# Project x before the token mixing, accumulate the up projection in PSUM, take the row neighbours by SBUF transfers, and use whole fp32 products ahead of the first pair

## The edit

- The down projection takes x instead of x1. `project` forms u = x @ down_w from the transposed x that is loaded anyway; then `mix_projected` forms zT = u^T A^T, where A = p/count + I is made in place by VectorE (`soft`). The turns of x1 and their copies are gone.
- The mixing product gives x1 = A x in PSUM, and the up projection is added to it there (`start=False`); VectorE reads x1 + norm bias (`base`) and, after the addition, x1 + z @ up_w + up bias (`moments`) from PSUM. Before, VectorE added x1 into `xt` and GpSimd made both sums with the biases.
- In the steps, the row neighbours come by SBUF-to-SBUF transfers (`shift_rows`, six for a sequence), and VectorE adds them in two operations (`add_rows`); the split product with `lap` is gone there.
- In the opening, every product of the front is a plain fp32 product with no splits; it has an order of its own on each engine. The first step's weight splits are shared out otherwise (tiles 0 and 1 ahead of it, not 0 to 2), and weight transfers are issued earlier.
- For the first 4 tiles of a step VectorE copies `h_hi` from the gelu's output, which ScalarE then computes once instead of twice. At the end of a step VectorE splits xT after the two halves of x3T instead of before them.

The core of the diff (semaphores, tables of slots and the order of the loads are cut):

```diff
-STEADY = dict(pen=0, hid=0, score=1, split_x=(3, 5), pt=(3, 5), pool=(4, 6), turn=(5, 7), down=(6, 8),
-              up=(7, 9), norm=(8, 10), x2=(9, 11), hi2=(10, 12), lo2=(11, 13), lap=(12, 14), split_xT=15,
...
+STEADY = dict(split_x=(1, 3), u=(2, 5), pt=(4, 6), pool=(5, 7), up=(7, 9), norm=(8, 10), q=(9, 11), react=(11, 13),
+              mix=(12, 14))
+HI_FROM = 4
...
@@ sync
+            def shift_rows(s, j):
+                sp.wait_ge(x2_made, 2 * s + j + 1)
+                for dst, to, source, n in ((above[j], 1, 0, MANY), (above[j], MANY + 1, MANY, P - 1 - MANY), (above[j], 0, 1, 1),
+                                           (below[j], 0, 1, MANY), (below[j], MANY, MANY + 1, P - 1 - MANY),
+                                           (below[j], P - 1, P - 2, 1)):
+                    sp.dma_start(dst[to:to + n, :], xt[source:source + n, j, :]).then_inc(shifted[j], 16)
...
@@ scalar
+            def hidden(p, t):
...
+                if t >= HI_FROM:
+                    act.wait_ge(out_done, n - 1)
+                    act.activation(h_hi[:, t % 2, :], h_slot(t), ACT.Gelu, bias=b1_sb[:, t:t + 1]).then_inc(hi_by_act, 1)
+                    act.wait_ge(hi_by_act, (HC - HI_FROM) * p + t - HI_FROM + 1)
+                act.activation(h_slot(t), h_slot(t), ACT.Gelu, bias=b1_sb[:, t:t + 1]).then_inc(gelu_made, 1)
...
@@ vector
+            def hidden(p, t):
...
+                if t < HI_FROM:
+                    dve.tensor_copy(h_hi[:, t % 2, :], h_slot(t)).then_inc(hi_by_dve, 1)
+                    dve.wait_ge(hi_by_dve, HI_FROM * p + t + 1)
+                dve.tensor_tensor(h_lo[:, t % 2, :], h_slot(t), h_hi[:, t % 2, :].bitcast(F32),
+                                  ALU.subtract).then_inc(h_lo_made, 1)
...
+            def soft(s):
...
+                for j in range(2):
+                    dve.scalar_tensor_tensor(prob[:, j, :], prob[:, j, :], rden[:, j:j + 1], ident[:, :],
+                                             ALU.mult, ALU.add).then_inc(soft_made, 1)
...
+            def add_rows(s, j):
+                k = 2 * s + j
+                dve.wait_ge(shifted[j], 96 * s)
+                dve.scalar_tensor_tensor(x3[:, j, :], above[j], zy[:, bass.ds(k, 1)], x3[:, j, :],
+                                         ALU.mult, ALU.add).then_inc(rows_made, 1)
...
+                dve.scalar_tensor_tensor(x3[:, j, :], below[j], zy[:, bass.ds(k, 1)], x3[:, j, :],
+                                         ALU.mult, ALU.add).then_inc(x3_made, 1)
...
                 for j in range(2 if front else 0):
...
+                    split_turned(s, j)
+                if more:
+                    dve.wait_ge(xT_hi_made, s)
+                    dve.tensor_tensor(xT_lo, xT_v, xT_hi.bitcast(F32), ALU.subtract).then_inc(xT_lo_made, 1)
...
@@ tensor
+            def project(s, j, dst):
                 for c in range(DC):
-                    last = pe.transpose(dst[:, c, :], src[:, c * P:(c + 1) * P], ident[:, :])
...
+                    last = pe.matmul(dst, xT_v[:, c, j * P:(j + 1) * P], adapter(2 * s + j)[0][:, c, :],
+                                     start=(c == 0), stop=(c == DC - 1))
+                last.then_inc(u_done, 1)
...
+            def mix_projected(s, j, dst):
+                pe.wait_ge(at_made, 2 * s + j + 1)
+                pe.wait_ge(u_copied, 2 * s + j + 1)
+                pe.matmul(dst, th_of(j), prob[:, j, :], start=True, stop=True).then_inc(zT_done, 1)
...
-                        pe.matmul(wide_of(j, mlp), lap[:, :], wide_hi[j], start=True, stop=False)
...
-                        pe.matmul(wide_of(j, mlp), lap[:, :], wide_lo[j], start=False, stop=True).then_inc(lap_done, 1)
...
+            def opening():
...
+                for j in range(2):
+                    mix_projected(0, j, zT_of[j])
+                    pe.wait_ge(x_in, 16)
+                    pe.matmul(x1_of[j], prob[:, j, :], xt[:, j, :], start=True, stop=True).then_inc(pool_done, 1)
+                for j in range(2):
...
+                    pe.matmul(x1_of[j], th_of(j), adapter(j)[1], start=False, stop=True,
+                              skip_group_check=True).then_inc(up_done, 1)
...
+                    pe.matmul(acc[j][:, :], lap, xt[:, j, :], start=True, stop=True).then_inc(lap_done, 1)
...
```

More of the change, by code:

```diff
@@ L144, in build @@
         b2_sb = sb("b2_sb", [P, SH])
+        lap = b2_sb[:, 0:P]
+        pt_i = b2_sb[:, P:P + NSEQ].bitcast(I32)
+        rows = b2_sb[:, P + NSEQ:P + NSEQ + 2]
         th = sb("th", [P, TOK])
@@ L315, in step @@
+            def step(p, front):
                 s = p + 1
-                at = STEADY if mlp else OPENING
                 more = front and not (isinstance(s, int) and s == NPAIR - 1)
-                if mlp:
-                    es = [index(1, 2 * p + j) for j in range(2)]
-                if mlp and front:
+                first = isinstance(p, int) and p == 0
+                es = [index(1, 2 * p + j) for j in range(2)]
+                if front:
                     es_next = [index(1, 2 * s + j) for j in range(2)]
-                if front:
@@ L325, in step @@
                     e2 = index(0, 2 * s + 2)
-                first = isinstance(p, int) and p == 0
-                for t in range(HC if mlp else OPENING_SLOTS):
-                    if mlp and t == 1 and not first:
+                for t in range(HC):
+                    if t == 1 and not first:
                         store(p - 1)
-                    if mlp and experts_at(t, LOAD_EXPERTS):
+                    if experts_at(t, LOAD_EXPERTS):
                         ahead, c = experts_at(t, LOAD_EXPERTS)
@@ L352, in step @@
[L352 to L363, removed]
-                sp.dma_start(xT_v[:, half_c, :], xT[half_rows, 0:TOK].rearrange("(c p) n -> p c n", p=P)).then_inc(hid_in[h], 16)
@@ L386, in _ @@
+                    if more:
+                        load_front(t, s + 1, 0, e2, 1)
+                    if more and t == LOADS["xT"]:
+                        load_xT(s + 1)
+                    for j in range(2 if front else 0):
+                        if t == LOADS["shift"][j]:
+                            shift_rows(s, j)
+                    if more and t == LOADS["x"]:
+                        load_x_after(s + 1)
+            opening()
+            step(0, True)
             with nc.sync.Fori(1, NPAIR - 2) as p:
-                step(p, True, True)
@@ L459, in _, with masks @@
-            step(-1, True, False)
-            step(0, True, True)
+            def masks():
+                fill(ident[:, :], 0.0)
+                fill(after[:, :], 0.0)
+                fill(before[:, :], 0.0)
+                fill(half[:, :], -0.5)
+                fill(lap, 0.0)
+                pool.wait_ge(masks_made, 5)
+                mark(ident[:, :], 1.0, 0, 1, -1, ALU.not_equal)
+                mark(after[:, :], 1.0, 0, 1, -1, ALU.is_ge)
+                mark(before[:, :], 1.0, 0, -1, 1, ALU.is_ge)
+                mark(lap, 1.0, -1, 1, -1, ALU.not_equal)
+                pool.wait_ge(masks_made, 9)
+                mark(lap, 1.0, 1, 1, -1, ALU.not_equal)
+                pool.wait_ge(masks_made, 10)
+                mark(lap[:, 0:1], 2.0, -1, 1, 0, ALU.not_equal, 1)
+                mark(lap[:, P - 1:P], 2.0, -(P - 2), 1, 0, ALU.not_equal, 1)
@@ new lines, in step @@
+            def step(p, front):
+                for t in range(HC):
+                    if t == RES_AT:
+                        residual(p)
+                    for j in range(2 if front else 0):
+                        if t == STEADY["up"][j]:
+                            root(p + 1, j)
+                        if t == STEADY["norm"][j]:
+                            neighbours(p + 1, j)
+            masks()
+            root(0, 0)
+            root(0, 1)
+            neighbours(0, 0)
+            neighbours(0, 1)
@@ L478, in step @@
+            def step(p, front):
                 s = p + 1
-                at = STEADY if mlp else OPENING
                 more = front and not (isinstance(s, int) and s == NPAIR - 1)
                 first = isinstance(p, int) and p == 0
-                for t in range(HC if mlp else OPENING_SLOTS):
-                    if mlp:
-                        n = HC * p + t
-                        act.wait_ge(h_done, n + 1)
-                        if not (first and t < 2):
-                            act.wait_ge(out_done, n - 1)
-                        act.activation(h_hi[:, t % 2, :], h_slot(t), ACT.Gelu, bias=b1_sb[:, t:t + 1]).then_inc(h_hi_made, 1)
-                        act.wait_ge(h_hi_made, n + 1)
-                        act.activation(h_slot(t), h_slot(t), ACT.Gelu, bias=b1_sb[:, t:t + 1]).then_inc(gelu_made, 1)
+                for t in range(HC):
+                    hidden(p, t)
@@ L545, in step @@
[L545 to L554 removed]
+                    if front and t == 0:
+                        attention_in(s)
@@ L555, in step @@
+                    if first and t + 3 < HC:
+                        split_weights_hi(t + 3)
```

(128 more changed lines are left out.)

797 lines of the change are left out of this document (373 added, 424 removed).

## What the kernel has to compute

```python
# L0: attention pooling over tokens, with a mask by the sequence's type
s   = tanh(x @ W1 + b1) @ v                        # 128 scores
p   = softmax(where(mask, s, -1e30), axis=-1)      # 128 x 128
x1  = x + (p @ x) / count
# L1: an adapter (one of 8 sets of weights, by the sequence), with a layer norm
z   = relu(x1 @ down_w + down_b)                   # 512 -> 128
y   = x1 + z @ up_w + up_b                         # 128 -> 512
x2  = x1 + layernorm(y) * g + b
# L2: a stencil over features and tokens (edges reflect)
x3  = x2 + zX*lap_features(x2) + zY*lap_tokens(x2) + zR*x2*(1 - x2)
# L3: a two-layer net; 384 outputs shared, 128 by the sequence's expert
h   = gelu(x3 @ W1 + b1)                           # 512 -> 2048
out = x3 + concat(h @ W2 + b2, h @ We[e] + be[e])
```

## Where the time went without the edit

| what | value |
|---|---|
| time, median of 3 runs (lowest to highest) | 926.7 us (925.13 to 928.01) |
| the profiled execution: its own time, its span | 924.42 us, 922.6 us |
| busy: TensorE, VectorE, ScalarE, GpSimd | 889.0 us (96%), 588.7 us (64%), 523.4 us (57%), 195.7 us (21%) |
| first product of the hidden layer | at 42.0 us |
| stage 174 to 228 us: TensorE busy, VectorE busy, granted clock | 54.00 us, 34.93 us, 1.00 |
| stage 0 to 62 us: TensorE busy, VectorE busy, granted clock | 36.35 us, 41.36 us, 0.75 |
| stage 62 to 120 us: TensorE busy, VectorE busy, granted clock | 53.59 us, 50.50 us, 1.00 |

### Its profile

The page is one execution under the profiler, slowest core; times in us unless marked ns, Lnnn a source line. Parts: engine busy times, 40 slices in busy tenths (PEclk is TensorE's granted clock), DMA queues, the critical chain, the costliest instruction groups (busy, mean ns, idle before and its releaser), DMA issues.

```text
span 922.6 us, 19032 instructions
## 1 busy us (share of the span) xinstructions
PE 889.0 (96%) x5624; PEld 800.1 (87%) x5624; DVE 588.7 (64%) x1274; ACT 523.4 (57%) x1080; POOL 195.7 (21%) x210
## 2 busy tenths in 40 slices
PE   5499999999999999999999999999999999999998
PEld 3288799989999999998999999999999999999997
DVE  4969847576574766657576674757657475665721
ACT  2477555656456565655656555565655656565532
POOL 3312131221303122121221312122130312212110
PEclk8589999999999999999999999999999999999999
DMA  8919335262343425334352533525244352633100
GB/s 238 330 59 258 98 87 160 69 163 94 99 154 97 138 85 156 94 90 155 96 148 85 144 118 85 159 81 158 91 108 153 85 154 69 165 96 94 60 14 23
DMA packets 139144, 110.92 MB, mean 120 GB/s; under 512 B 13556, under 2 KB 114548, under 8 KB 139124
## 3 DMA queue, kind: packets, MB, share of 16 engines
q1 hardware_dynamic: 138832, 110.66, 41.4%
q10 hardware_dynamic: 292, 0.03, 0.0%
HBM read 102.26 MB, written 8.39 MB: 120 GB/s over the span
## 4 chain that ended last, share of the span: by engine, by line
PE 91%; DVE 5%; issue 1%; ACT 1%; DMA 1%; POOL 0%; SPq 0%; DVEq 0%; ACTq 0%
PE h_ps L803 38%; PE acc L820 37%; PE small L897 3%; PE turn L828 2%; PE sc L855 2%; PE wide L835 2%; PE wide L837 2%; PE wide L839 1%; DVE w2e_lo L623 1%; PE sc L862 1%; PE wide L918 1%; PE wide L916 1%; PE wide L828 1%; PE sc L870 1%; DMA xT_raw<-in_xT 1%
## 5 line engine op out<-in xcount | busy, mean ns | idle before, releaser
L488 ACT ACTIVATE h_hi<-h_ps,cols 128x256 fp32r<-128x256 f32 x256 | 121.4, 474 | 341.7 <-PE h_ps L803 338.2
L684 DVE TENSOR_TENSOR h_lo<-h_ps,h_hi 128x256 fp32r<-128x256 f32 x256 | 108.6, 424 | 271.4 <-ACT h_ps L490 271.4
L820 PE MATMUL acc<-w2e_hi,h_hi 128*128 128x512 f32 x512 | 212.8, 416 | 2.0 <-DVE h_lo L684 1.7
L820 PE MATMUL acc<-w2e_lo,h_hi 128*128 128x512 f32 x512 | 201.0, 393 | 0.0
L820 PE MATMUL acc<-w2e_hi,h_lo 128*128 128x512 f32 x512 | 200.9, 392 | 0.0
L803 PEld LDWEIGHTS h_ps<-x3T_hi,w_hi 128*128 128x128 f32 x1024 | 156.8, 190 | 20.7 <-issue 1.1
L803 PE MATMUL h_ps<-x3T_lo,w_hi 128*128 128x256 f32 x1024 | 166.6, 285 | 1.8 <-DVE x3T_lo L775 1.8
L803 PE MATMUL h_ps<-x3T_hi,w_hi 128*128 128x256 f32 x1024 | 164.6, 284 | 0.8 <-ACT x3T_hi L560 0.8
L803 PE MATMUL h_ps<-x3T_hi,w_lo 128*128 128x256 f32 x1024 | 164.8, 284 | 0.0
L803 PEld LDWEIGHTS h_ps<-x3T_lo,w_hi 128*128 128x128 f32 x1024 | 141.3, 192 | 3.1 <-DVE x3T_lo L775 2.1
L803 PEld LDWEIGHTS h_ps<-x3T_hi,w_lo 128*128 128x128 f32 x1024 | 141.4, 192 | 0.0
(11 more groups left out here) (135 smaller groups left out, 1109.8 us busy)
## 6 DMA issues: line engine op xcount, KB each, us to landing
w2e_raw<-in_we SPq DMA_DIRECT2D x256, 128.0 KB, 2.4
xt<-in_x SPq DMA_DIRECT2D x16, 512.0 KB, 3.4
out_x<-res SPq DMA_DIRECT2D x32, 256.0 KB, 2.1
ub_sb<-in_ub SPq DMA_DIRECT2D x31, 256.0 KB, 4.4
lnb_sb<-in_lnb SPq DMA_DIRECT2D x31, 256.0 KB, 5.4
dw_sb<-in_dw SPq DMA_DIRECT2D x31, 256.0 KB, 3.3
uw_sb<-in_uw SPq DMA_DIRECT2D x31, 256.0 KB, 5.0
lng_sb<-in_lng SPq DMA_DIRECT2D x31, 256.0 KB, 4.6
```

The lines of the kernel that those rows point to most:

```text
L488: act.activation(h_hi[:, t % 2, :], h_slot(t), ACT.Gelu, bias=b1_sb[:, t:t + 1]).then_inc(h_hi_made, 1)
L684: dve.tensor_tensor(h_lo[:, t % 2, :], h_slot(t), h_hi[:, t % 2, :].bitcast(F32), ALU.subtract).then_inc(h_lo_made, 1)
L820: last = pe.matmul(acc[j][:, :], v[:, t % 2, j * P:(j + 1) * P], w[:, t, cols], start=(t == 0 and i == 0), stop=(t == HC - 1 and i == 2))
```

## Measured

Change in run time: -2.9%.

| what | before | after |
|---|---|---|
| time, median of 4 runs (lowest to highest) | 927.36 us (925.13 to 928.28) | 899.77 us (899.29 to 901.16) |
| ratio, 95% interval | | 0.9714 [0.9691, 0.9737] |
| profiled execution: time, span | 924.42, 922.6 us | 901.16, 899.1 us |
| first hidden-layer product | 42.0 us | 34.0 us |
| score projection in the second pair's step | 110.83 us | 102.92 us |

The kernel is 27.6 us faster by the medians and 23.5 us by the two profiled spans. Those 4 us say nothing of the mechanism: the profiled execution of before is 2.9 us under its median, that of after 1.4 us over, and beside the later experiments before took 925.0 to 925.7 us.

A forecast was written before the change was run, and what follows sets the result against it. The prediction took TensorE to bound the repeated part and VectorE the first step. It summed 926.7 - 19 (pairs) + 3 (h_lo) - 8 (opening) + 2 (first step) = 905 us, and predicted 904 us, range 888 to 918.

The forecast's parts named there:

- The pair is bound by TensorE, so what leaves its list shortens it, 19 us in all.: Repeated part: TensorE is always busy, so a pair gets net 1.36 us shorter, 19 us over 14 pairs, without new waits.
- The new mixing products: Repeated part, per pair: two new products mixing the projected 128 columns add an estimated 0.45 us on TensorE.
- VectorE's copy of h_hi and the later split of xT use up the slack of h_lo; 0.2 us a pair, 3 us.: Each step's first tile: later split (about 0.8 us) and copy (about 0.4) use up 0.96 us slack; 3 us lost.
- The row transfers might hold up each pair: Strongest way to slower: row shifts or longer VectorE slots make each pair wait 3 us, 945 us; chance of slower 0.06.
- The first hidden-layer product starts 8 us earlier, because turns, splits and the second down projection leave the chain.: Opening: start at 42.0 us comes 8 us earlier as these leave; fp32 products and a softmax scaling come in.
- the fp32 products run at a low clock: Opening: the fp32 products that join the first hidden-layer product's chain run at a low clock; no separate size given.
- The first step stays bound by VectorE, 2 us back.: First step: VectorE still binds, with one more weight tile to split and the added copies, giving 2 us back.

## Looking back

### Why the prediction was right on the time, and where its steps missed

The main cause of the outcome: TensorE sets the length of a pair, and 1.37 us of its work per pair went away, of which 1.09 us arrived; 14 pairs give 15 of the 23.5 us between the two profiled executions. The other 8 us (the score projection in the second pair's step at 102.92 instead of 110.83 us) come from the opening and the first step: 5.0 us of them ahead of the first step's seventh hidden tile (of 16) and 2.9 us behind it, where the chain runs through VectorE's list. Only a part of them could be given a cause. The forecast was 904 us, 888 to 918; measured were 899.8, 27.6 us under before by the medians.

- *The pair is bound by TensorE, so what leaves its list shortens it, 19 us in all.* Right. With the projection of x issued twice in the steps, 1.78 us of products more, a pair took 55.27 instead of 53.49 us and the kernel 925.1 us, the time before. The new mixing products cost 0.22 us each, as estimated.
- *VectorE's copy of h_hi and the later split of xT use up the slack of h_lo; 0.2 us a pair, 3 us.* The mechanism is right, the size too small: 0.37 us a pair. With ScalarE making h_hi again the step was 53.12 us and the kernel 894.4 us, 5.3 us faster than the change. What was missed is that h_lo need not be later than TensorE's turn to cost time: it came 0.03 us before the score product ended, and the load of the next stationary operand could no longer run under that product. Before, `h_lo` was written at 167.77 us and that load began at 168.35 us, 0.38 us ahead of the product: the slack was 0.58 us and not the 0.96 that were forecast from the product's start. Measured against the end of the score product `h_lo` came 0.93 us later after the change, 0.35 us more than that. The split of xT alone, priced at 0.8 us of slack, delayed VectorE by about 0.4 us (its sums start 1.23 us after the step's first product, before 0.84) and cost nothing once the copy was gone.
- *The row transfers might hold up each pair* (the way to a slower kernel, 945 us). They do not: without them a pair stays at 53.49 us and the kernel at 899.3 us.
- *The first hidden-layer product starts 8 us earlier, because turns, splits and the second down projection leave the chain.* The size is right, 34.0 instead of 42.0 us; the reasons only in part. In five traces with the new opening the start lay at 33.2 to 35.4 us. With the projection put back behind the mixing it was 39.0 and 38.5 us in two kernels, so about 4.8 us are that. With the stencil split again it was 35.6 us, 1.6 us over the mean in one trace, which is not sure. With the mixing and up products split again it was 33.7 us: those splits were not on the chain. The rest (a norm in two operations instead of three, sums in PSUM) was not tried alone. The premise that the fp32 products run at a low clock holds for a part of them: from 10 to 20 us the granted clock was 1.00, with TensorE busy for 9.44 of the 10 us; it was half (0.50) from 24 to 34 us, after TensorE had stood still from 20 to 24 us.
- *The first step stays bound by VectorE, 2 us back.* This step failed, in its size and in treating the earlier start as gained in full. VectorE does bind, from the seventh hidden tile of the first step on: from there the change takes 38.4 us to the second pair's score projection, where before took 41.4. That is 3 us less and not 2 more; what makes it shorter was not tried alone. From the first hidden-layer product to that tile, on the other hand, the change takes 30.5 us, before 27.5, so 3 of the 8 us of start are lost again. The chain of the change does not pass its first product there, but the transfer queue: the next sequence's down bias stands behind the last weight groups, is issued at 56.2 us and made TensorE wait 2.0 us, and the products behind the wait ran at a granted clock of 0.50 (from 60 to 63 us). So with the projection put back behind the mixing, where the start came 5.0 us later, the second pair came 0.7 us later and the end, 900.3 us, 0.5 us. With two weight groups issued behind that bias the wait was 0.4 us and the clock 1.00 from 55 to 65 us. Then the projection behind the mixing started 3.1 us later, its second pair came 3.2 us later, and the kernel took 2.0 us more by the medians (900.6 against 898.6 us), with ranges of runs that touch. VectorE's splits of the weights hold TensorE in every one of these traces (4.1 us in the change); what that costs was not isolated. Nor was it shown how the 5.0 us ahead of the seventh tile divide between the pieces of the rebuilt front. Earlier weight transfers by themselves are not it: the kernel before with its last weights issued in the opening took 923.8 us beside 925.0, ratio 0.9991 [0.9978, 1.0004].

The queue's order is a place where the Trainium skill can be read beside the trace. DMA: Bandwidth & Descriptors, section Issuing engines are not separate DMA queues, says that transfers from several issuing engines share the same 16 DMA engines, so that more issuers only save issue time. No run here moves transfers to another issuer; the trace shows that the DMA engines were full, with a share of 0.90 to 1.11 from 10 to 34 us. What cost time here was the place in one issuer's list: moving two weight groups behind the small transfer cut that wait to 0.4 us.

So the sum came out close (22 us forecast, 23.5 us between the two profiled executions) by luck in part, because two errors balanced: the loss at h_lo was about 2 us larger than forecast, and the first step gave back none of the 2 us that were forecast. It gave back none because in it, too, two misses balanced: 3 us less where VectorE binds, 3 us more ahead of that.

### What to carry to other kernels

Where one engine's list is the length of a loop, price a change by the pieces of the chain that leave or join that list, and then read the step from iteration to iteration after it: a loss of 0.37 us per pair was invisible in busy time (53.40 of 53.50 us) and in the waits of the products (0.2 us in all), and stood at the loads of the stationary operand only as idle time without a releaser (8.1 us in all, 1.5 before). Slack of a producer must also cover the load of the stationary operand that its consumer would otherwise hide. An earlier start is worth its full length only if what follows is not waiting for something else, here for another engine's splits and for a small transfer behind large ones in one in-order queue.

### What the runs showed of the hardware that was not expected

In the opening the plain fp32 products ran at the full granted clock (1.00 from 10 to 20 us, TensorE busy for 9.44 of the 10 us), where the kernel before, with 6.38 us busy in that stretch, was granted 0.68. The busy time alone does not tell the two apart: with the projection put back behind the mixing 6.34 us busy in that stretch went with 1.00. 4 us of standing still (0.06 us busy from 20 to 24 us) were followed by a clock of 0.50 from 24 to 34 us. After the 2.0 us wait for the bias the 512-column products followed each other at 0.43 instead of 0.23 us. The granted clock was 0.50 from 60 to 63 us there, which the mean of 0.92 over 60 to 80 us does not show.
